# Causal cross attention: four score banks instead of six, two small-job banks, a new job order

**Profiler page.** One profiled execution on the slowest core, in us unless ns is written; L12 is line 12 of the kernel. 1 busy time (PEld: TensorE's weight loads), 2 busy tenths in 40 slices (PEclk: granted clock), 3 DMA queues, 4 the chain that ended last, 5 costly groups with the idle time before them and its releaser, 6 DMA issues. The chain is left out here.

```text
span 2181.7 us, 37723 instructions
## 1 busy us (share of the span) xinstructions
PE 1591.2 (73%) x9274; PEld 1045.4 (48%) x9275; DVE 1385.0 (63%) x4509; ACT 799.4 (37%) x1710; POOL 679.4 (31%) x903
## 2 busy tenths in 40 slices
PE   5979999579999947856565666566554258999990
PEld 4855555446776624433333333333332155666760
DVE  2544444444444435899999999999999443444436
ACT  1214444111111103747575757575765221111110
POOL 1321111023223214234444444444543402323221
PEclk9999999689999965878686868786765578999995
DMA  7400000311111124000000000000020051011103
GB/s 261 149 5 11 10 10 6 117 41 33 32 34 33 30 87 154 6 1 7 1 6 1 6 1 6 1 6 1 6 116 1 0 198 49 31 34 34 31 29 116
DMA packets 57878, 92.69 MB, mean 42 GB/s; under 512 B 5968, under 2 KB 47760, under 8 KB 57232
## 3 DMA queue, kind: packets, MB, share of 16 engines
q1 hardware_dynamic: 40944, 61.70, 8.1%
q0 software_dynamic: 7488, 20.46, 3.0%
q10 hardware_dynamic: 9312, 9.18, 1.4%
HBM read 74.81 MB, written 16.52 MB: 42 GB/s over the span
## 5 line engine op out<-in xcount | busy, mean ns | idle before, releaser
L1453 PE MATMUL c_t<-ident,c_prob 128*128 128x128 f32 x512 | 113.0, 360 | 305.8 <-POOL c_prob L1252 305.7
L1940 DVE MATCH_REPLACE8 w_up<-c_top,w_up 128x256 f32<-128x256 f32 x768 | 308.2, 408 | 1.6 <-issue 1.5
L1252 POOL TENSOR_TENSOR c_prob<-w_up,c_prob 128x512 f32<-128x512 f32 x128 | 162.6, 1270 | 447.6 <-ACT c_prob L1809 447.6
L2441 ACT ACTIVATE e_hid<-e_raw 128x512 f32<-128x512 f32 x156 | 98.3, 630 | 529.7 <-DVE e_raw L2471 529.7
L1936 DVE MAX8 c_top<-w_up 128x8 f32<-128x256 f32 x768 | 286.5, 413 | 3.3 <-DVE c_top L1936 3.2
L2391 PE MATMUL e_u<-w_up,e_xgT 128*128 x624 | 285.6, 601 | 1.9 <-DVE e_xgT L2451 1.4
L2412 PE MATMUL e_yb<-w_down,e_hidT 128*128 x1248 | 282.5, 379 | 1.1 <-DVE e_hidT L2459 1.1
L2412 PEld LDWEIGHTS e_yb<-w_down,e_hidT 128*128 128x128 f32 x1248 | 231.2, 190 | 30.7 <-issue 2.5
L1453 PEld LDWEIGHTS c_t<-ident,c_prob 128*128 128x128 f32 x512 | 72.9, 179 | 349.1 <-POOL c_prob L1252 291.5
L2471 DVE TENSOR_TENSOR e_raw<-e_u,r_bias_up 128x512 f32<-128x512 f32 x156 | 107.9, 692 | 147.3 <-PE e_u L2391 147.3
L1809 ACT ACTIVATE c_prob<-w_up,c_neg_max 128x256 f32<-128x256 f32 x256 | 115.8, 500 | 193.0 <-DVE w_up L1940 192.9
(11 more groups left out here) (315 smaller groups left out, 2841.1 us busy)
## 6 DMA issues: line engine op xcount, KB each, us to landing
w_up<-in_L_up SPq DMA_DIRECT2D x16, 1024.0 KB, 14.1
w_down<-in_L_down SPq DMA_DIRECT2D x16, 1024.0 KB, 12.0
r_bias_up<-in_L_b_up SPq DMA_DIRECT2D x2, 4096.0 KB, 18.6
c_cT<-in_ctxT SPq DMA_DIRECT2D x16, 256.0 KB, 2.7
x_rows<-x_all SPq DMA_DIRECT2D x2, 2048.0 KB, 8.9
w_down<-ys SPq DMA_DIRECT2D x16, 256.0 KB, 3.0
k_rows<-ys ACTq DMA_DIRECT2D x16, 256.0 KB, 2.8
x_all<-in_x ACTq DMA_DIRECT2D x1, 2048.0 KB, 13.0
```

Source lines behind the costliest of these rows:

```text
L1252: nc.gpsimd.tensor_tensor(prob[:, u % 2, :, :], kept[:, u % 2, :, :], prob[:, u % 2, :, :], ALU.subtract).then_inc(c_p_ready, 1)
L1453: last = nc.tensor.transpose(t_bank[:, c:c + P], prob[:, u % 2, h, kt * P:(kt + 1) * P], g.ident[:, :])
L1940: last = nc.vector.match_replace(rest[:, u % 2, h, :], top8[:, u % 2, h, r, :], src[h], NEG)
L2441: nc.scalar.activation(hid[:, c * 512:(c + 1) * 512], raw[:, c * 512:(c + 1) * 512], func)\
```

**Starting point.**

- time, median of 3 runs: 2184.67 us (2183.85 to 2189.17)
- the profiled execution: time, span: 2183.49 us, 2181.7 us
- whole span, busy: TensorE, VectorE, ScalarE, GpSimd: 73%, 63%, 37%, 31%
- the causal attention in the span: from about 152 to 397 us
- one round in the loop: 28.3 us

**Task.**

```python
def _L0_xattn_ref(q, k, v, Wq, Wk, Wv, Wo):          # q = x, k = v = ctx_1024
    qh, kh, vh = _split_heads(q @ Wq.T), _split_heads(k @ Wk.T), _split_heads(v @ Wv.T)
    scores = jnp.einsum('bhqd,bhkd->bhqk', qh, kh) / np.sqrt(D_K).astype(np.float32)
    scores = jnp.where(causal, scores, -jnp.inf)
    attn = jax.nn.softmax(scores, axis=-1)
    out = jnp.einsum('bhqk,bhkd->bhqd', attn, vh)
    return out.transpose(0, 2, 1, 3).reshape(B, S, D_MODEL) @ Wo.T
...
x = _layernorm(x + _L0_xattn_ref(x, ctx_1024, ctx_1024, ...), axis=-1)
```

**Patch.** Every s or t job uses the same four banks, so each waits for the reader of the job directly before it. The freed banks make a second small-job bank: `project_qk` of half 0, `project_v`, `to_tokens` and `tail` write to `j_even`, the rest (`turn_x`, `project_qk` of half 1, `turn_maxima`, `turn_context`) to `j_odd`; their readers follow. In TensorE's order, `project_v` moves from behind `gather` of the first half to between the two mirror jobs of the second half; `turn_x` moves behind both of these; and the last `score` of the round moves ahead of the next round's `project_qk`. The waits move with the banks. VectorE takes four maxima in a row before it normalizes, and copies the values later. The branches for uses without a projection, which do not occur, are gone.

```diff
-    BANKS = ((0, 1, 2, 3), (4, 5, 0, 1), (2, 3, 4, 5), (0, 1, 2, 3),
-             (4, 5, 0, 1), (2, 3, 4, 5), (0, 1, 2, 3), (0, 1, 4, 5))
+    BANKS = ((0, 1, 2, 3),) * 8
...
-        banks = [core.ps(f"{tag}_b{n}") for n in range(6)]
+        banks = [core.ps(f"{tag}_b{n}") for n in range(PAIRS)]
         o_bank = core.ps(f"{tag}_o")
-        j_bank = core.ps(f"{tag}_j")
+        j_even, j_odd = (core.ps(f"{tag}_j{n}") for n in range(2))
...
                 def project_qk(j, m):
+                    j_bank = j_odd if m else j_even
...
                 def body(i, age, last):
                     score(i, 0, 0)
                     if age > 0:
-                        if project and age > 1:
+                        to_tokens(i - STEP, 0)
+                        if age > 1:
                             pe.wait_ge(ctxT_ready, i - STEP)
-                        to_tokens(i - STEP, 0)
-                        pe.wait_ge(ctx_ready, i - STEP + HALF)
                         turn_maxima(i - STEP, 1)
                         mirror(i - STEP, 1, 0, (i, 0))
-                        if project and age > 1:
+                        if age > 1:
+                            pe.wait_ge(ctx_ready, i - STEP + HALF)
                             tail(i - 2 * STEP)
                         mirror(i - STEP, 1, 1, (i, 0))
-                    if project and age > 1:
-                        pe.wait_ge(norm.summed, i - STEP)
+                        pe.wait_ge(maxT_ready, i)
                     project_qk(i, 1)
                     score(i, 0, 1)
                     if age > 0:
                         gather(i - STEP, 1)
-                    pe.wait_ge(qk_ready, i + STEP)
-                    project_v(i)
 
                     score(i, 1, 0)
-                    pe.wait_ge(v_ready, i + STEP)
+                    if age > 1:
+                        pe.wait_ge(norm.summed, i - STEP)
+                    elif age > 0:
+                        pe.wait_ge(ctx_ready, i - STEP + HALF)
                     if age > 0:
                         to_tokens(i - STEP, 1)
-                        pe.wait_ge(ctx_ready, i)
                     turn_maxima(i, 0)
                     mirror(i, 0, 0, (i, 1))
+                    if age > 0:
+                        pe.wait_ge(ctx_ready, i)
+                    project_v(i)
+                    mirror(i, 0, 1, (i, 1))
+                    pe.wait_ge(maxT_ready, i + HALF)
                     if not last:
                         turn_x(i + STEP)
-                    mirror(i, 0, 1, (i, 1))
+                    score(i, 1, 1)
                     if not last:
-                        if cross:
-                            pe.wait_ge(cT_loaded, i + 2 * STEP)
+                        pe.wait_ge(cT_loaded, i + 2 * STEP)
                         pe.wait_ge(xT_ready, i + 2 * STEP)
+                        pe.wait_ge(v_ready, i + STEP)
                         project_qk(i + STEP, 0)
-                    score(i, 1, 1)
                     gather(i, 0)
-                    if project and age > 0:
-                        if not last:
-                            pe.wait_ge(qk_ready, i + STEP + HALF)
+                    if age > 0:
                         turn_context(i - STEP)
 
                 batches(pe, body)
-                if project:
-                    pe.wait_ge(ctxT_ready, last_base)
                 to_tokens(last_base, 0)
-                pe.wait_ge(ctx_ready, last_base + HALF)
+                pe.wait_ge(ctxT_ready, last_base)
                 turn_maxima(last_base, 1)
                 mirror(last_base, 1, 0, (B * STEP, 0))
-                if project:
-                    tail(last_base - STEP)
+                pe.wait_ge(ctx_ready, last_base + HALF)
+                tail(last_base - STEP)
                 mirror(last_base, 1, 1, (B * STEP, 0))
                 gather(last_base, 1)
-                if project:
-                    pe.wait_ge(norm.summed, last_base)
+                pe.wait_ge(norm.summed, last_base)
                 to_tokens(last_base, 1)
-                if project:
-                    turn_context(last_base)
-                    tail(last_base)
+                pe.wait_ge(maxT_ready, last_base + STEP)
+                turn_context(last_base)
+                tail(last_base)
 
             @block.scalar
             def _(act):
...
                 def body(i, age, last):
-                    maximum(i, 0, 0, 0)
+                    for j in range(PAIRS):
+                        maximum(i, 0, 0, j)
                     if age > 0:
                         normalize(i - STEP, 0)
-                    for j in range(1, PAIRS):
-                        maximum(i, 0, 0, j)
                     if age > 1:
-                        if project:
-                            add(i - 2 * STEP)
-                            norm.vector_moments(nc, dve, i - 2 * STEP)
-                        else:
-                            norm.vector_scale(nc, dve, i - 2 * STEP, g.x_all)
+                        add(i - 2 * STEP)
+                        norm.vector_moments(nc, dve, i - 2 * STEP)
                     for j in range(PAIRS):
                         maximum(i, 0, 1, j)
-                    values(i)
-
-                    maximum(i, 1, 0, 0)
+
+                    for j in range(PAIRS):
+                        maximum(i, 1, 0, j)
                     if age > 0:
                         normalize(i - STEP, 1)
-                    for j in range(1, PAIRS):
-                        maximum(i, 1, 0, j)
+                    values(i)
                     if not last:
                         take_x(i + STEP)
-                    if project and age > 1:
+                    if age > 1:
                         norm.vector_scale(nc, dve, i - 2 * STEP, g.x_all)
                     for j in range(PAIRS):
                         maximum(i, 1, 1, j)
                     if age > 0:
-                        if project:
-                            context(i - STEP)
-                        else:
-                            norm.vector_moments(nc, dve, i - STEP)
+                        context(i - STEP)
 
                 batches(dve, body)
                 normalize(last_base, 0)
```

More of the change, by code:

```diff
@@ L685, in turn_x @@
                         for t in range(QT):
-                            last = nc.tensor.transpose(j_bank[:, k * S + t * P:k * S + (t + 1) * P],
+                            last = nc.tensor.transpose(j_odd[:, k * S + t * P:k * S + (t + 1) * P],
                                                        xb[:, t, k * P:(k + 1) * P], g.ident[:, :])
@@ L703, in project_v @@
                         for k in range(KC):
-                            last = nc.tensor.matmul(j_bank[:, t * D:(t + 1) * D], cT[:, k, t * P:(t + 1) * P],
+                            last = nc.tensor.matmul(j_even[:, t * D:(t + 1) * D], cT[:, k, t * P:(t + 1) * P],
                                                     w.wv[:, k * D:(k + 1) * D], start=k == 0, stop=k == KC - 1)
@@ L745, in turn_maxima @@
                     for c in range(2 * QT):
-                        last = nc.tensor.matmul(j_bank[:, c * P:(c + 1) * P], pieces[:, c, :], g.ident16[:, :],
+                        last = nc.tensor.matmul(j_odd[:, c * P:(c + 1) * P], pieces[:, c, :], g.ident16[:, :],
                                                 start=True, stop=True)
@@ L793, in to_tokens @@
                             c = (qt * 2 + t) * P
-                            last = nc.tensor.transpose(j_bank[:, c:c + P],
+                            last = nc.tensor.transpose(j_even[:, c:c + P],
                                                        raw[:, t * S + qt * P:t * S + (qt + 1) * P], g.ident[:, :])
@@ L811, in tail @@
                         for k in range(KC):
-                            last = nc.tensor.matmul(j_bank[:, qt * D:(qt + 1) * D], ctxT[:, k, qt * P:(qt + 1) * P],
+                            last = nc.tensor.matmul(j_even[:, qt * D:(qt + 1) * D], ctxT[:, k, qt * P:(qt + 1) * P],
                                                     w.wo[:, k * D:(k + 1) * D], start=k == 0, stop=k == KC - 1)
@@ L901, in maxima @@
                     wait_reuse(act, t_ps, i + m * HALF)
-                    nc.scalar.activation(maxT[:, :, :], fold(j_bank[:, :], 2), ACT.Copy).then_inc(maxT_ready, HALF)
+                    nc.scalar.activation(maxT[:, :, :], fold(j_odd[:, :], 2), ACT.Copy).then_inc(maxT_ready, HALF)
                 def exponentials(i, m, kt, at):
@@ L953, in take_x @@
                     wait_reuse(dve, v_ps, j)
-                    nc.vector.tensor_copy(xT[:, :, :], fold(j_bank[:, :], KC)).then_inc(xT_ready, STEP)
+                    nc.vector.tensor_copy(xT[:, :, :], fold(j_odd[:, :], KC)).then_inc(xT_ready, STEP)
                 def values(j):
@@ L959, in values @@
                     nc.vector.tensor_copy(val[:, :, :].rearrange("p t (n c) -> p t n c", c=WIDE)[:, :, :, 0:DK],
```

(10 more changed lines are left out.)

**Estimate beforehand.** TensorE was taken to bound the loop; 1.04 + 0.63 + 0.2 - 0.15, about 1.7 us a round, gives 10 us over six rounds, plus perhaps 1 us in filling and draining: 2174 us, range 2167 to 2181 us.

**After the run.** The kernel needs nearly the same time, 0.36% more.

The changed kernel took 2191.3 us (median of 17 runs, 2189.34 to 2198.14) where the kernel before, run in turn with it, took 2184.02 us (17 runs, 2181.99 to 2189.17). The ratio is 1.0036, 95% interval 1.0029 to 1.0044: slower by 0.36%, where 2167 to 2181 us and a faster kernel were predicted. The profiled execution took 2190.35 us, with a span of 2188.6 us.

A forecast was written before the change was run, and what follows sets the result against it.

The forecast's parts named there:

- What bounds the loop: Loop round of 28.30 us: TensorE is the bound, busy for 26.32 us at the full granted clock.
- the 1.04 us: TensorE's stop before the turn of the maxima, first half of a round: to go wholly, 1.04 us gained.
- the 0.94 us: The same stop in the second half: to go only in part, 0.2 us gained, some 0.7 us left waiting for GpSimd.
- the price of the bank waits: Second half's score job, without the value projection in front, waits for the last of four maxima: 0.15 us lost a round.
- The mirror job behind the turn of x: Second half of a round: its wait for exponentials, 0.63 us hidden in busy time, should go, covered by the value projection.
- The filling rounds: Rounds before the full loop rounds: with the draining rounds, perhaps 1 us gained.
- The way to be slower: Score and mirror jobs: eight waits a round for the reader directly before, 0.5 us each, giving 2196 us; slower: 0.04.

**Why the prediction was wrong.**

**The main cause.** A score or mirror job is eight products, two for each of four banks. With four score banks each job needs the banks of the job directly before it; in the loop six of the eight jobs of a round wait for that job's readers, and each pays nearly its full length behind the last of the four reads. The score and mirror products of a round grew from 8.1 to 10.6 us, mostly by that, where the stops in front of the turns of the maxima fell by only 1.8 us. The four banks alone, put into the kernel before, took 2214.26 us against 2184.03 us: they cost 30 us. The new order and the second small-job bank together give back 23 us of that (2191.3 us), which is not enough; what each of the two gives was not separated. The changed kernel with a fifth score bank, its new order untouched, took 2181.54 us. It uses eight banks in this stage, as the kernel before does (six, one for small jobs, one for `gather`); the changed kernel uses seven, so it gave up one score bank more than the second small-job bank needed.

**What bounds the loop: right.** TensorE sets the round. Of its two stops in front of the turn of the maxima, the 1.04 us went wholly, as forecast. Of the 0.94 us only 0.23 us was left, less than the 0.7 us that was forecast to remain, but that is luck: the score job ahead of the turn had become so slow (1.57 us instead of 0.71 us) that TensorE came late to the pieces. With five banks, where that job is faster, the stop was 0.8 us. The prediction had also misread when TensorE would come to that turn: its own rows give 253.35 - 0.94 - 1.99 + 0.15 = 250.6 us, not 250.9, and with the pieces ready at 251.5 us nearly the whole stop would have stayed.

**The step that failed: the price of the bank waits.** The prediction said that the score job of the second half, without the value projection in front, would lose 0.15 us to the last of four maxima. It lost 0.86 us, and the prediction gave the other jobs nothing at all. It seems to have taken a bank's share of a job for a quarter of it, though it gives no such figure. The share is not a quarter. Eight products of 640 ns each, by the profile, fit into a job of 1.14 us, so they overlap four- or fivefold, and the last bank alone takes almost as long as all four. In the changed kernel a job that waited ended 0.75 us (256 columns) or 1.18 us (512 columns) after the last read, whatever had run before; a job without waits takes 0.71 or 1.14 us. The first mirror job took 1.80 us instead of 1.14, the second 0.98 instead of 0.71, the last score job 1.90 instead of 1.14. With the other jobs that is 2.5 us more a round. When the job was made to begin with its last bank, the two jobs that wait for exponentials in the second half ended 0.77 and 1.20 us after it: three banks' head start was worth nothing there. Elsewhere it was worth about 0.3 us a job: there the first products of the four banks start some 0.1 us apart when they start together, which is not explained. The Trainium skill, "TensorE: Matmul & The Clock Gate", Part 3 (Packing small matmuls), says that products on different strips of 32 rows run concurrently in the array. These jobs give each bank such a strip, and the overlap in the trace agrees.

**The mirror job behind the turn of x: partly right.** The value projection was to cover its wait of 0.63 us. It went from 1.34 to 0.99 us, so 0.35 us; the rest is again the last bank's length, and with five banks the job took 0.71 us.

**The filling rounds: forecast as a gain of 1 us, they lost 7.7 us.** There is no older batch yet whose small jobs could cover the waits, so TensorE stood still several times, in front of its groups and inside them, and behind that the granted clock read 0.67 (170 to 175 us) and 0.53 (190 to 197 us), where the kernel before has 1.00. The two projections in the second of these stretches took 2.08 and 1.91 us instead of 1.13 and 1.03. With products that nobody reads put into two of the stops, the clock stayed at 1.00 and the filling was 4.2 us shorter. The other 3.4 us were not isolated; the waits for the last bank, which are in these rounds too, are what the trace offers for them. The same page of the Trainium skill, in its section on HAM oscillation, says that an idle gap while a kernel waits for a transfer brings the array back to half its clock, and that the products after it pay for it. The slow projections agree with the second half of that. The first half is not so simple here: no stop in front of a group in the two stretches was longer than 0.74 us, none was a wait for a transfer, and the kernel before stood still for 1.17 us at 182.14 us and kept 1.00.

**The way to be slower was named, and given 4 in 100.** The prediction's rival said that eight waits a round might cost 0.5 us each, 4 us a round, and the time rise to 2196 us. That is the mechanism that won, with about 2.5 us a round; what was missing was to price a wait from the length of a job in the rows.

**What to carry to other kernels.**

Where a group of small products on different row strips fills several banks, price a bank wait by the last reader's end plus the length of a whole job, not a share of it. Then one spare bank can pay: here it took 10 us off the changed kernel. So count the banks that are in use before giving two away for one. Look for lost time inside groups too: the busy time of a group held 2.5 us of new waits a round while the stops in front of the groups fell. And look at the filling rounds by themselves, for the work that covers a wait in the loop isn't there yet.

**What the runs showed of the hardware.**

Where the banks were taken in the order in which they come free, the length of a wide or narrow job behind its last read hardly varied. For the mirror job of the second half it was 0.75 us in the changed kernel; with four banks and the old order the last exponential ended at 271.47 + 2.06 = 273.53 us and the job at 272.12 + 2.16 = 274.28 us, 0.75 us again; with the last bank first it was 0.77 us in this job, and some 0.3 us more in others.

The clock's drops moved with small changes. With four banks and the old order, loop rounds took 31.14 us at a clock of 1.00 or 32.72 us with one stretch at 0.76 (238 to 245 us), with the same work in them; and filling two stops at the start brought a drop at the end (0.72 from 384 to 390 us) that the kernel without the filling did not have.
